# Graph network on one core: second layer's messages written once by source block, read back and summed by one-hots; node update inside the block loops

## The diff under test

Layer 0's loop also counts, for each node block, how many edges have their source in it, and gives each edge its place in the order of source blocks. In layer 1 a tile's messages are written by one plain indirect DMA to their places in one DRAM table, with the source id as a 161st column; nothing is added on the way, and no equal-source matrix is made. The edge loop works in pairs of halves, with transposes in place of the folding matmuls. The zeroed copies and their read-back go. In the bilinear loop each block first reads its messages, contiguous rows, 512 at a time; VectorE compares their ids with the block's 128 nodes, and TensorE sums the messages by these one-hots ahead of the update; the scalar products go into TensorE with the sides of the matmul swapped. In layers 0, 2 and 3 the sums stay on chip, and block b-1 is transposed and multiplied inside block b's loop; in layers 0 and 3 its update follows there as well.

```diff
-HALVES = T // BT
+PAIRS = T // HT
+MW = 161
+READ = 2 * BT * P
...
-agg_dram = {l: scratch(f"agg{l}", (NB * P, CNT_COL + 4)) for l in FC}
-copies = [scratch(f"copy{j}", ((NB + 1) * P, D)) for j in range(BT)]
-src_rows = scratch("src_rows", (TA, P))
+msgs = scratch("msgs", (T * P + READ, MW))
...
+def source_regs(eng, b):
+    return [eng.value_load(tab_s[0:1, row, ds(b, 1)], min_val=lo, max_val=hi)
+            for row, lo, hi in ((0, 1, T), (1, 0, 2 * T), (2, 0, T * P))]
+def blocks(eng, peel, body):
+    for b in range(peel):
+        body(b, b)
+    with eng.Fori(peel, NB) as b:
+        body(b, peel)
...
 if l == 1:
+    barrier(sp, "sp")
+    with sp.Fori(0, NB) as b:
+        n, base, start = source_regs(sp, b)
+        with sp.Fori(0, n) as i:
+            g = base + i
+            for a in range(2):
+                row = nc.s_assert_within(start + (i * READ + a * (BT * P)), 0, T * P + BT * P,
+                                         skip_runtime_bounds_check_because=
+                                         "the last read of a block starts below its end")
+                sp.wait_ge(q["mm_done"][a], g + 1)
+                sp.sem_inc(go, 1)
+                sp.wait_ge(q["rows_in"][a], g * 16 + 16)
+                sp.sem_inc(go, 1)
+                sp.dma_start(gathered[:, ds(g % 2 * 2 + a, 1), :, :].rearrange("p o j c -> p (o j c)"),
+                             msgs[ds(row, BT * P), :].rearrange("(p j) c -> p (j c)", p=P))\
+                    .then_inc(q["rows_in"][a], 16)
...
+if not first or h >= 2:
+    pool.wait_ge(q["got"][(h + 2) % R], i * 64 + (0 if h < 2 else 64))
+pool.sem_inc(q["landed"], 1)
 pool.wait_ge(q["idx_ready"], g + 1)
 held()
-pool.wait_ge(q["out_ready"], g + 3)
+pool.wait_ge(q["out_ready"], i * 2 + (h // 2 + 3))
 held()
 for j in range(BT):
-    if not (first and h == 0):
-        pool.wait_ge(q["got"][j], g * 16)
-    pool.sem_inc(q["landed"] if j == BT - 1 else go, 1)
     s0 = h * BT + j
     pool.indirect_dma_start(
-        copies[j][:, :], bass.IndirectOffsetOnAxis(ap=idx_slot[:, s0:s0 + 1], axis=0),
-        gathered[:, h, j, :], None, compute_op=ALU.add).then_inc(q["got"][j], 16)
+        msgs[:, :], bass.IndirectOffsetOnAxis(ap=idx_slot[:, s0:s0 + 1], axis=0),
+        gathered[:, h, j, :], None).then_inc(q["got"][h], 16)
...
-for c in copies:
-    for b0 in (0, 13):
-        act.dma_start(c[b0 * P:(b0 + 13) * P, :].rearrange("(b p) d -> p b d", p=P),
-                      zero[:, 0:13 * D].rearrange("p (b d) -> p b d", d=D)).then_inc(ssem["filled"], 16)
+act.dma_start(msgs[T * P:T * P + READ, :].rearrange("(p j) c -> p (j c)", p=P),
+              zero[:, 0:READ // P * MW]).then_inc(ssem["filled"], 16)
...
-    act.wait_ge(asem["agg_stored"], b * 16 + (16 * past + 16))
-    w = CNT_COL + 1 if l == 0 else CNT_COL
     nc.scalar.activation(agg_stage[:, 0:w], ps_node[:, 0:w], ACT.Copy)\
         .then_inc(asem["agg_out"], 1)
...
+    if first > 0:
+        convolved(b - 1)
+blocks(act, 1, block_edges)
+transposed(NB - 1)
+convolved(NB - 1)
...
+def transposed(b):
+    pe.wait_ge(nsem["aT"], past + b + 1)
+    for c, rows in enumerate(chunks[l]):
+        last = tr(banks[7][0:rows, P * c:P * c + P], agg_stage[:, P * c:P * c + rows], ident[:, :])
+    last.then_inc(nsem["aT_ps"], 1)
+def convolved(b):
+    pe.wait_ge(nsem["aT"], past + b + 2)
+    for c, rows in enumerate(chunks[l]):
+        last = mm(ps_win[:, 0:CW], aggT[0:rows, 0, P * c:P * c + P], wconv[l][0:rows, c, :],
+                  start=(c == 0), stop=(c == 3))
+    last.then_inc(nsem["conv_ps"], 1)
...
+with pe.Fori(0, PAIRS) as u:
+    pe.wait_ge(q["out_ready"], u + 1)
+    acc = ps[:, ds(u % 2 * (3 * 512), 3 * 512)].rearrange("p (t c) -> p t c", t=3)
+    for t in range(3):
+        mm(acc[:, t, 0:3 * D], zeros_bf[:, 0:P], zeros_bf[:, 0:3 * D], start=True, stop=False)
+    with pe.Fori(0, np_) as p:
+        f = u * np_ + p
+        for a in range(2):
+            pe.wait_ge(q["coef_ready"][a], f + 2)
+            pe.wait_ge(q["fold_ready"][a], f + 1)
             for j in range(BT):
...
+                last = tr(banks[6 + a][0:GN * KW, P * j:P * j + P],
+                          coef[:, a, j, :, :].rearrange("p r k -> p (r k)"), ident[:, :])
+            last.then_inc(q["fold_done"][a], 1)
+        for a in range(2):
+            pe.wait_ge(q["fold_ready"][a], f + 2)
+            pe.wait_ge(q["nodes_in"][a], f * 16 + 16)
             for j in range(BT):
-                last = mm(ps_w[:, a, j, 0:D], coefT[0:GN * KW, a, P * j:P * j + P],
+                t, c = (a * BT + j) // 3, (a * BT + j) % 3
+                last = mm(acc[:, t, D * c:D * c + D], coefT[0:GN * KW, a, P * j:P * j + P],
                           nodes[0:GN * KW, a, :], start=False, stop=False)
...
+            last.then_inc(q["step_done"][a], 1)
+    for t in range(3):
+        last = mm(acc[:, t, 0:3 * D], zeros_bf[:, 0:P], zeros_bf[:, 0:3 * D], start=False, stop=True)
+    last.then_inc(q["pair_done"], 1)
...
+    if first > 0:
+        convolved(b - 1)
+blocks(pe, 1, block_edges)
+pe.wait_ge(asem["agg_out"], past + NB + 1)
+transposed(NB - 1)
+pe.wait_ge(nsem["conv"], past + NB)
+convolved(NB - 1)
...
+n, base, _ = source_regs(pe, b)
+pe.wait_ge(z["axT"], b + 1)
+mm(banks[0][:, 256:256 + D], zeros_bf[:, 0:P], zeros_bf[:, 0:D], start=True, stop=False)
+with pe.Fori(0, n) as i:
+    g = base + i
+    for a in range(2):
+        pe.wait_ge(q1["hot_ready"][a], g + 1)
+        for j in range(BT):
+            last = mm(banks[0][:, 256:256 + D], hot[:, a, j, :],
+                      gathered[:, ds(g % 2 * 2 + a, 1), j, 0:D].rearrange("p o c -> p (o c)"),
+                      start=False, stop=False)
+        last.then_inc(q1["mm_done"][a], 1)
+mm(banks[0][:, 256:256 + D], zeros_bf[:, 0:P], zeros_bf[:, 0:D], start=False, stop=True)\
+    .then_inc(z["agg_ps"], 1)
+pe.wait_ge(z["ax"], b + 2)
 for h in range(2):
     last = tr(banks[0][:, P * h:P * h + P], xs[:, h, 0:P], ident[:, :])
 last.then_inc(z["axT_ps"], 1)
-pe.wait_ge(z["axT"], b + 1)
+pe.wait_ge(z["axT"], b + 2)
...
-        last = mm(banks[3][:, 0:S], zT[:, q % 2, P * c:P * c + P], wt,
-                  start=(q == 0 and c == 0), stop=(q == NG - 1 and c == 3))
+        h = c % 2 * S
+        last = mm(banks[3][h:h + S, 0:P], wt, zT[:, q % 2, P * c:P * c + P],
+                  start=(q == 0 and c < 2), stop=(q == NG - 1 and c >= 2))
     last.then_inc(z["z_mm"], 1)
+pe.wait_ge(z["acc"], b + 1)
+mm(banks[3][:, P:P + S], acc_sb, two_eye[:, :], start=True, stop=True).then_inc(z["out"], 1)
...
+n, base, _ = source_regs(dve, b)
+dve.wait_ge(z["ax"], b + 1)
+v.tensor_scalar(node_id[:, :], iota[:, :], blk128[:, ds(b, 1)], None, ALU.add).then_inc(z["nid"], 1)
+dve.wait_ge(z["nid"], b + 1)
+dve.sem_inc(go, 1)
+with dve.Fori(0, n) as i:
+    g = base + i
+    for a in range(2):
+        dve.wait_ge(q1["rows_in"][a], g * 16 + 32)
+        dve.wait_ge(q1["mm_done"][a], g + 2)
+        v.tensor_tensor(hot[:, a, :, :],
+                        gathered[:, ds(g % 2 * 2 + a, 1), :, D:MW].rearrange("p o j c -> p (o j) c")
+                        .broadcast_to([P, BT, P]),
+                        node_id[:, :].unsqueeze(1).broadcast_to([P, BT, P]), ALU.is_equal)\
+            .then_inc(q1["hot_ready"][a], 1)
+dve.wait_ge(z["ax"], b + 2)
...
-    with dve.Fori(0, HALVES // 2) as u:
+    with dve.Fori(0, PAIRS) as u:
+        with dve.Fori(0, np_) as p:
+            f = u * np_ + p
+            for a in range(2):
+                tile = ds(u * HT + a * BT, BT)
+                dve.wait_ge(q["coef_ready"][a], f + 1)
+                v.scalar_tensor_tensor(
+                    hit24[:, a, :, :], dst_grp[:, tile].unsqueeze(2).broadcast_to([P, BT, GN]),
+                    pass24[:, ds(p, 1)], iota24[:, :].unsqueeze(1).broadcast_to([P, BT, GN]),
+                    ALU.subtract, ALU.is_equal).then_inc(q["hit_ready"][a], 1)
+                dve.wait_ge(q["fold_done"][a], f + 1)
+                dve.wait_ge(q["hit_ready"][a], f + 1)
+                v.tensor_tensor(
+                    coef[:, a, :, :, :], hit24[:, a, :, :].unsqueeze(3).broadcast_to([P, BT, GN, KW]),
+                    meta[:, tile, :].unsqueeze(2).broadcast_to([P, BT, GN, KW]), ALU.mult)\
+                    .then_inc(q["coef_ready"][a], 1)
         for a in range(2):
             g = u * 2 + a
             tile = ds(g * BT, BT)
...
+            slot = u % 2 * 2 + a
+            dve.wait_ge(q["off_own"], g * 3 + 1)
+            v.tensor_tensor(in_blk[:, :, :], src_blk[:, tile].unsqueeze(2).broadcast_to([P, BT, NB]),
+                            blk_id[:, :].unsqueeze(1).broadcast_to([P, BT, NB]), ALU.is_equal)\
+                .then_inc(q["off_own"], 1)
+            dve.wait_ge(q["off_own"], g * 3 + 2)
+            v.tensor_tensor(in_blk[:, :, :], in_blk[:, :, :],
+                            off[:, :].unsqueeze(1).broadcast_to([P, BT, NB]), ALU.mult)\
+                .then_inc(q["off_own"], 1)
```

(207 more changed lines are left out.)

281 lines of the change are left out of this document (83 added, 198 removed).

## The computation

```python
# layer 1
row, col = (edge_index[0], edge_index[1])        # src, dst
xj = node_features[col]
m0 = s @ Wm_ss * dist * INV8 + einsum('eui,ei->eu', v, r_vec) @ Wm_vv * (...)
m1 = (s @ Wm_sv)[:, :, None] * r_vec[:, None, :] * INV8 + einsum('eui,uw->ewi', v, Wm_vs) * dist[...] * INV_SQRT32
...   # messages through Lm_s, Lm_v, summed over `row`; then with Wu_ss, Wu_vv, Wu_sv, Wu_vs:
...   # products of every feature of the node with every feature of its sum
x = _layernorm(x + _L1_gnn_ref(x, edge_index, edge_attr_4, ...), axis=-1)
```

## Where the time went without the edit

| what | us |
|---|---|
| median of 3 runs | 6068.0 (6064.13 to 6073.07) |
| the profiled execution, its own time / its span | 6076.16 / 6074.4 |
| busy TensorE / VectorE / ScalarE / GpSimd | 4632.9 / 3001.8 / 1650.5 / 3920.9 |
| mean granted TensorE clock, share of full speed | 0.783 |

### One profiled run, no edit

How to read it: one execution, slowest core, us unless ns; L and a number is a source line. 1 busy time by engine, 2 the same in 40 slices (tenths; PEclk the granted TensorE clock), 3 DMA queues, 4 the chain that set the end, 5 groups by cost and what they waited for, 6 DMA issues and landing times. The chain is left out here.

```text
span 6074.4 us, 106768 instructions
## 1 busy us (share of the span) xinstructions
PE 4632.9 (76%) x21924; PEld 2783.7 (46%) x21925; DVE 3001.8 (49%) x7144; ACT 1650.5 (27%) x5170; POOL 3920.9 (65%) x3399
## 2 busy tenths in 40 slices
PE   3888888776666666666399997777878678888885
PEld 2444434435445554544277774333333344444443
DVE  4444444334444444444499995444444344444443
ACT  1333333321111111111022222333333223333331
POOL 0777777507888888888444432777777337777771
PEclk9888888886666666666577666888888879999997
DMA  4222222325656655655300001222222212222222
GB/s 123 77 78 77 78 76 78 81 84 91 87 86 87 88 86 87 87 85 86 72 0 0 0 0 34 75 76 74 76 75 74 72 49 76 75 76 76 74 76 71
DMA packets 438835, 428.64 MB, mean 71 GB/s; under 512 B 128216, under 2 KB 368008, under 8 KB 438680
## 3 DMA queue, kind: packets, MB, share of 16 engines
q0 software_dynamic: 233856, 266.94, 23.9%
q1 hardware_dynamic: 174310, 132.91, 7.9%
q10 hardware_dynamic: 30642, 28.52, 1.5%
HBM read 317.16 MB, written 110.87 MB: 70 GB/s over the span
## 5 line engine op out<-in xcount | busy, mean ns | idle before, releaser
L578 POOL DMA_INDIRECT gathered<-table,idx_slot x2448 | 2324.7, 950 | 1150.4 <-issue 1116.6
L560 POOL DMA_INDIRECT copy<-gathered,idx_slot x808 | 1308.0, 1619 | 451.2 <-ACT gathered L728 233.8
L747 ACT ACTIVATE ebuf<-ps,mask_k 128x96 f32<-128x96 f32 (+1 forms) x3030 | 750.0, 339 | 1114.7 <-PE ps L897 1104.5
L904 PE MATMUL ps<-ebuf 128*128 128x448 f32 (+1 forms) x1512 | 860.4, 655 | 111.8 <-ACT ebuf L747 72.0
L1345 DVE TENSOR_TENSOR ebuf<-ps,gathered 128x256 f32<-128x256 f32 x606 | 257.2, 425 | 1291.3 <-POOLq L576 1096.2
L886 PE MATMUL ps<-w,hidT 64*128 64x192 f32 (+1 forms) x4872 | 772.5, 380 | 4.4 <-ACT hidT L703 4.4
L886 PEld LDWEIGHTS ps<-w,hidT 64*128 64x128 f32 (+1 forms) x4872 | 579.0, 209 | 371.6 <-issue 331.0
L897 PE MATMUL ps<-ebuf 128*32 128x320 f32 x4848 | 468.7, 460 | 236.6 <-DVE ebuf L1355 236.1
L1350 DVE TENSOR_TENSOR ebuf<-ps,gathered 128x384 f32<-128x384 f32 x1212 | 612.5, 546 | 0.0
L926 PE MATMUL ps<-ebuf 128*120 128x128 f32 x1616 | 342.8, 379 | 335.7 <-DVE ebuf L1291 335.6
L878 PE MATMUL ps<-attr,w 128*128 128x256 f32 (+1 forms) x1224 | 548.5, 533 | 38.8 <-DMA attr<-in_a8T 14.5
(11 more groups left out here) (267 smaller groups left out, 5581.9 us busy)
## 6 DMA issues: line engine op xcount, KB each, us to landing
ebuf<-src_rows SPq DMA_DIRECT2D x202, 256.0 KB, 3.6
gathered<-table,idx_slot POOLq DMA_INDIRECT x2448
ebuf<-table SPq DMA_DIRECT2D x202, 75.0 KB, 2.1
copy<-gathered,idx_slot POOLq DMA_INDIRECT x808, 3.4
agg<-agg_stage ACTq DMA_DIRECT2D x50, 224.0 KB
agg_in<-agg SPq DMA_DIRECT2D x50, 224.0 KB, 2.7
table<-ebuf SPq DMA_DIRECT2D x25, 400.0 KB, 2.3
copy<-aggT ACTq DMA_DIRECT2D x8, 1040.0 KB
```

The costliest lines, as they stand in the source:

```text
L560: pool.indirect_dma_start(copies[j][:, :], bass.IndirectOffsetOnAxis(ap=idx_slot[:, s0:s0 + 1], axis=0), gathered[:, h, j, :], None, compu ...
L578: pool.indirect_dma_start(gathered[:, h, j, 0:D], None, table[l][:, :], bass.IndirectOffsetOnAxis(ap=idx_slot[:, h * BT + j:h * BT + j + 1 ...
L747: last = nc.scalar.activation(stage[:, a, c1:c1 + V * m].rearrange("p (m c) -> p m c", c=V), win_chunks[:, c0:c0 + step * (m - 1) + 1:step ...
L904: mm(ps_node[:, 0:wagg], s2[:, a, :], stage[:, a, 0:wagg], start=False, stop=False)\
```

## A guess before measuring

The prediction took GpSimd's scatters to bound layer 1's edge loop, and TensorE and VectorE to fill the bilinear stage. Its terms, -485 - 62 - 205 - 20 + 70 + 453 = -249 us, gave near 5820 us; it said 5850 us, from 5620 to 6090 us.

## Measured

Run time went down by 4.0%.

The kernel after takes 5822.4 us (median of four, 5816.0 to 5826.0) against 6066.1 us: the ratio is 0.960, 95% interval 0.958 to 0.962, some 244 us less. The profiled execution took 5816.03 us over a span of 5814.3 us.

What follows compares the result with a forecast made beforehand.

Steps and rivals of the forecast that it cites:

- the edge loop: Layer 1, bound by GpSimd's scatters: plain writes make a half 5.3 us and 202 halves 1070 us, gaining about 485 us.
- the pauses: Between loops: node phases of 84 us in three layers go into loops that wait for gathers, 205 us off.
- 391 more: Last scatter to layer 2's first gather: 453 us lost in the bilinear stage, 62 us of read-back gone.
- all the rest: Outside layer 1's rewriting: 205 us off for node phases, 20 us for zeroed copies, 70 us put back inside loops.
- the sum phase of a block: Bilinear stage: summing some nine halves of 512 messages takes 12 to 23 us a block; with exposed chain starts, block 43 us.
- its loss of 453 us: Bilinear stage, 25 blocks: 43 us a block instead of 24.9 us, 1075 us instead of 622 us.
- Little overlaps: Bilinear blocks: VectorE makes one-hots only after the block before, and the update waits for the sum.
- The work moved into the block loops: Node-phase work inside the loops that wait for gathers: 70 us put back.
- The 20 us for the zeroed copies: Zeroing of the copies goes: 20 us taken off.
- The way to a slower kernel: Layer 1: a plain scatter costs GpSimd 1.86 us like the adding one; loop about 1500 us, kernel 6280 us; slower 0.17.

## Afterwards

### Why the time fell, and where the prediction missed

The prediction gave 5850 us (5620 to 6090) from terms that sum to -249 us; the profiled executions differ by 260 us. That the sum held is in part luck, since misses of opposite sign met: the bilinear loop cost some 120 us more than forecast, and the edge loop, the pauses and the block loops together some 140 us less.

**The main cause.** Two gains and one price make the 260 us. Layer 1's edge loop became 520 us shorter, mainly since its scatters no longer add (464 us of it came with the add alone); the stretch behind it, where the messages now have to be summed, became 511 us longer; and the pauses between the loops became 251 us shorter, as far as the trace tells because the node phases moved into the loops. So the rewriting of layer 1 won only 9 us on balance, where the prediction had 94 us (485 less, 391 more), and the kernel is faster by about what the pauses gave, where the prediction had 155 us from all the rest.

**The edge loop.** A scatter that adds takes GpSimd 1.56 us, a plain one 0.97 us, about as long as a gather, and 0.30 us lie between two. In layer 1's edge loop GpSimd issued 808 of them back to back, so the loop went from 1554 to 1034 us. Taking only the add off the old kernel, which leaves sums out, brought its loop to 1090 us and the kernel to 5599.8 us; putting only the add into the new one brought its loop back to 1509 us. The rest of the change (pairs of halves, no wait per copy, and the place from a running count in the stead of the equal-source matrix) is worth 56 us in this loop. By the traces, 46 of these are scatters that VectorE's work on the old structure had held up: the scatters fill 834 us in the old loop without the add and 788 us in the new one. The main use of the rest is that it makes the plain write possible: each message gets a row of its own, and nothing has to be summed in DRAM. The prediction took 5.3 us for a half of four scatters; it took 5.1 us.

**The pauses.** They went from 205 to 113 us, 167 to 99 us and, at the end, 117 to 26 us, 251 us in all, forecast 205 us. No run moved the node phases alone. But the trace shows layer 0's 200 node matmuls, which started from 1192 to 1248 us in the pause, starting from 236 to 1184 us, nearly all inside the loop; and the pauses stay as long when the add is taken off the old kernel (207, 171, 117 us) or put into the new one (119, 98, 26 us).

**What the plain write costs later.** The messages have to be summed somewhere, and the bilinear loop now does it, 676 us before and 1246 us after. Priced by VectorE, on which that loop ends, the 570 us are 216 us more work and 354 us more idle time. The work is the one-hots (167 us) and products slowed by GpSimd (+86 us), less two short operations that GpSimd no longer slows (-54 us), and 15 us of node ids and statistics. The idle time is 147 us for reads, 102 us for TensorE and 15 us for the node ids ahead of one-hots, 61 us for the copy of the finished sum, and 59 us at 2.45 us a block ahead of the node ids, less some 30 us of waits of the old loop that are gone. In the code three register loads stand ahead of the node ids; no run tells what of the 2.45 us is theirs.

**The step that missed: the sum phase of a block.** The prediction put a block at 43 us, 24.9 us as before and so 18 us for the sums of some nine halves, TensorE's matmuls at 12 to 23 us with the start of each chain exposed. A block took 49.8 us, 22.8 us more than the old one. In a block of ten halves (the mean is 9.8) the phase is 22.9 us: 4.3 us until the first matmul, 15.3 us of matmuls, 2.4 us of gaps between them, and 0.9 us until the update starts. So the matmuls were sized right, the first of them at the 1.2 GHz level; what was left too small are the two ends and the waits for reads. With a quarter of the bytes read the kernel took 5759.5 us, 63 us less, and a block 47.1 us: the gaps were gone, and TensorE alone set the pace of the sums. The ends no run changed. The prediction also cut the old loop at 3621 us, where it ends at 3674 us, and so took 24.9 us for a block that took 27.0 us; that makes its 43 us too low, but not its loss of 453 us, as the 24.9 us stand on both sides of it.

**Little overlaps, as forecast.** The one-hots of a block start behind the last operation of the block before on VectorE, and the update waits for the sum; only the first four reads of a block run ahead, beside the update before it. That step held: a sum phase of 22.9 us and an update of 27.5 us, about as long as the whole old block, add up.

**GpSimd beside VectorE.** VectorE's products of 1024 columns averaged 2.17 us before and 3.04 us after, since GpSimd's products now start with them. In the old loop 44 of the 100 ran alone and took 1.21 us, and 56 ran beside GpSimd and took 2.93 us. With GpSimd's operations cut to 32 columns in the new kernel they took 1.26 us and the kernel 5710.3 us, 112 us less. The contention is not new, and VectorE's short operations at a block's end gained what they lost to it before (1.70 to 0.26 us and 1.05 to 0.33 us), so its net cost in the change is about 86 - 54 = 32 us of VectorE's time. Four products take 11.94 us together with GpSimd's work and 4.82 us without it. The Trainium skill, SBUF — State Buffer, section "SBUF: two separate sides", says that a VectorE operation with two SBUF inputs and a GpSimd operation that reads SBUF take turns for a whole instruction on a shared pair of ports. The trace agrees: these products read both inputs from SBUF, and VectorE's products with one input in PSUM (line 1317) stay at 1.21 us beside GpSimd.

**The work moved into the block loops was nearly free.** The prediction put 70 us back for the transposes, matmuls, updates and the counting of sources inside the loops. The three loops took 1037, 1020 and 1021 us against 1029, 1020 and 1020 us. GpSimd issues gathers there back to back, 0.95 us and 0.30 us, and the other engines had the time. Layer 0's loop, which also counts at some 4.8 us of VectorE a block, grew by 8 us: 24 of its gathers, one for nearly every block, start while VectorE's running count (line 1423, 1.89 us) is under way and take 1.53 to 1.56 us. The 20 us for the zeroed copies are not shown: the first gather came 9 us earlier, but it came 8.5 us earlier in the old kernel without the add too, which still zeroes them.

**The way to a slower kernel** was a plain scatter as long as the adding one. With the add left in, the new kernel takes 1509 us for the loop, which the prediction put at about 1500 us, and, less the 126 us for zeroing the table, 6284 us in all, which it put at 6280 us; the plain one just isn't that long.

### What to carry to other kernels

Where GpSimd issues indirect DMAs without pause, the length of one instruction is the stage's time; a scatter without an add is worth a reordering of the output only if the sum that it leaves over is cheap elsewhere: here it took 511 of 520 us back. Price that sum by the whole chain of hand-overs (read, compare, multiply, copy) on the engine that sets the stage, not by the matmuls alone, and see what runs ahead while the chain waits. Work put into a loop that waits for another engine's issue can be nearly free, as here, and the phase that it replaces is then won.

### What was not expected of the hardware

That a plain scatter is as short as a gather was assumed, and held: an indirect DMA of 128 rows took GpSimd 0.95 to 0.97 us as a gather of 640 bytes a row and as a plain scatter of 640 or 644 bytes a row, and 1.56 us as an adding scatter, in old and new code alike.

Not expected was that VectorE can hold up the issue of such a DMA. A scatter that starts while VectorE compares or multiplies two operands of 480 or 512 columns ends a fixed time behind VectorE's end, some 0.85 us for a plain one, and so takes up to 1.5 us; a gather that starts under the running count takes 1.53 to 1.56 us and ends 0.75 us behind it. The held-up scatters were worth 46 us in layer 1's edge loop.
